# Second-layer attention scores as two stacked products a pair, laid out by way of scratch memory

## The chip, the cores and the metric

One core of one Trainium2 chip runs the whole kernel. The metric is the device time of one execution in microseconds (us); lower is better. Three runs of the kernel before took 704.35, 706.31 and 705.64 us.

## The reference

Two cross-attention layers, one after the other, on 4 batches of 1024 rows with 320 features, and a context of 64 tokens with 192 features. Cut to what matters here:

```python
# layer 1 (the second layer), 8 heads of 40 features
enc, ca = encoder_hidden_states[:, :60], encoder_hidden_states[:, 60:]
hs = _mha(hidden_states @ Wq, enc @ Wk, enc @ Wv)     # scores * 40**-0.5, softmax over 60 keys
ca_q1 = einsum('btc,th->bch', ca, Wq_ca)[:, indices]  # 4 tokens; 1024 rows picked from 192 channels
ca_hs1 = _mha(ca_q1, residual, residual)
ca_hs2 = _mha(ca_hs1 @ Wq, ca @ Wk_ca, ca @ Wv_ca)
out = (hs + ca_hs2) @ Wout + b_out + residual
```

Layer 0 is one attention with 20 heads of 16 features over the 64 tokens, an output product and a residual. The change concerns `scores` of `hs` alone: q times k for 8 heads, with the largest score of each row taken off.

## The kernel before, in words

All activations lie transposed, features on partitions and rows on columns. A batch of 1024 rows is worked in two halves of 512 columns (`s` = 0, 1). To keep float32 precision with the faster `float32r` products, a matrix is split into a high and a low part (`q1H`, `q1L`), and a product is the sum of high x high, low x high and high x low.

The program is software-pipelined by hand. Three lists of steps, `START` (lines 181 to 203), `STEADY` (204 to 235) and `LAST` (237 to 245), give one order, and every engine runs its own part of each step in that order (`run`, line 438). START works the first half of batch 0 and begins the second half; STEADY is the body of a loop of three turns; a step of it with a 1 behind its name belongs to the next batch. LAST finishes the second half of batch 3. So a second half of layer 1 (`b, 1`) is worked at the head of a turn beside layer 0's first half of the next batch; a first half of layer 1 (`b + 1, 0`) is worked at the tail of a turn beside layer 0's second half.

Ring R0 gives layer 0 three PSUM banks in turn and ring R1 three to layer 1. `wait_free`, `filled`, `wait_full` and `read` are their semaphores; `wait_read` waits until a bank's contents have been read. `products` (line 1184) is the helper in which almost all products are recorded as line 1192.

The steps of layer 1 around the change:
- `project1` (lines 773, 1028, 1310): three tiles of q, eight products each. ScalarE writes `q1H`, VectorE `q1L`. SyncE (line 547) waits for the third tile and copies the last 32 rows, which belong to the channel attention, into `GS` in three transfers.
- `naturals`, `maxima1`: transposes of the hidden rows, and q times high keys, of which VectorE takes the largest score of each row and head (line 1038), negated, into `nmax1`.
- `shift1` (lines 788, 1342): four transposes on TensorE put these maxima into 8 rows; ScalarE copies them to `nmaxT1`.
- `scores1` (lines 792, 1349): for each of four pairs of heads, TensorE adds up products of block-diagonal keys `KB1H`, `KB1L` with `q1H`, `q1L`, three for each of the five combinations of a tile and a pair, and one of `ones1` with `nmaxT1` that takes the maxima off. That is 4 + 7 + 4 + 4 = 19 products a half. ScalarE takes the exponential into `P1` (line 797).
- `sums1`, `values1`, `normalize1`, `output1`: row sums, probabilities times values into `o1`, division, output product.
- `keys1`, `tokens1` on POOL (lines 625, 639): block-diagonal keys of the next batch from `KT1`, and `CAS` from `TOK`. `load_keys1` on SyncE (line 533) loads both from scratch.

Layer 0 already uses stacked scores. Its `project0` on SyncE (line 498) moves parts of q into `QS0` by SBUF to SBUF transfers of 32 rows each: three for each of ten pairs, so 30 a half, at line 507, in the loop (in START SyncE issues 20 of them, and ScalarE's queue 10). `shift0` on SyncE (line 509) then sends the negated maxima `nmaxT0` into the same tile in three transfers. `attend0` (line 1239) multiplies `KS0` and `QS0`, one product a pair.

At the start `store_context` (line 516) writes keys, tokens and values of all batches to scratch, and `context_done` waits until they have landed.

The memory `PO1` holds `o1` (three slots of 512 columns), `P1` (four slots) and, in the channel attention, `PCA` and `P3S`.

## Time and profile before

| what | value |
|---|---|
| median of three runs | 705.64 us (704.35 to 706.31) |
| the profiled execution | 704.4 us |
| its span, first to last instruction | 702.3 us |
| mean granted TensorE clock | 0.939 of full speed |
| TensorE busy (products) | 630.0 us, 90% of the span |
| VectorE, ScalarE busy | 358.9 us (51%), 293.8 us (42%) |
| POOL busy | 95.4 us (14%) |
| DMA moved | 48.38 MB, mean 69 GB/s |

Times inside the profile are microseconds from the start of the span, ns where said. PE is TensorE's products, PEld its weight loads, DVE VectorE, ACT ScalarE, POOL GpSimd, SP SyncE; SPq is the issue of transfers by SyncE. L1192 is line 1192 of the kernel. Buffer numbers are left out of names: `nmaxT` is `nmaxT0` or `nmaxT1`, `QS` is `QS0`. A product's busy time overlaps that of the next, so its price in a row of products is the distance from start to start.

### The profile page before, as it was taken

How to read it: one execution, taken by the hardware profiler on the slowest of the kernel's cores; microseconds unless marked ns; L12 is line 12 of the kernel's file. 1: busy time of each engine (PE TensorE's matmuls, PEld its weight loads, DVE VectorE, ACT ScalarE, POOL GpSimd, SP SyncE). 2: the span in 40 equal slices, each digit the busy share in tenths (PEclk: the TensorE clock that was granted, in tenths of full speed). 3: DMA queues.
4: the chain of work that ended last, by engine and by line, in shares of the span. 5: the costliest groups of instructions: out<-in, count | busy, mean ns of one | idle time of the engine just before them, and what ended most of it. 6: DMA issues, size and time to landing. Idle time of an engine off the chain costs nothing.

```text
span 702.3 us, 10658 instructions
## 1 busy us (share of the span) xinstructions
PE 630.0 (90%) x3670; PEld 421.9 (60%) x3670; DVE 358.9 (51%) x657; ACT 293.8 (42%) x587; POOL 95.4 (14%) x78
## 2 busy tenths in 40 slices
PE   4888979999999898999999898999999988999794
PEld 2765755675566665675557566675557656664462
DVE  4646452837752445537753435446663445466403
ACT  2234426443345454543354444533354445433161
POOL 4241500050040020050040010040031010000000
PEclk9979999999989979999889979999999979999996
DMA  8946350124101331024101341015100440000002
GB/s 257 275 114 210 96 152 1 26 64 114 33 2 39 89 117 52 22 50 128 37 1 27 87 124 58 17 40 143 37 1 12 101 125 12 1 13 1 0 1 75
DMA packets 35277, 48.38 MB, mean 69 GB/s; under 512 B 13140, under 2 KB 17668, under 8 KB 35233
## 3 DMA queue, kind: packets, MB, share of 16 engines
q1 hardware_dynamic: 33024, 41.72, 22.0%
q0 software_dynamic: 1248, 4.72, 2.3%
q10 hardware_dynamic: 960, 1.31, 0.7%
q8 instruction: 33, 0.54, 0.3%
q14 instruction: 12, 0.09, 0.0%
HBM read 17.85 MB, written 9.60 MB: 39 GB/s over the span
## 4 chain that ended last, share of the span: by engine, by line
PE 67%; DVE 14%; ACT 7%; issue 6%; DMA 3%; SPq 1%; POOL 1%; ACTq 0%; DVEq 0%; POOLq 0%
PE bank L1192 48%; PE bank L1408 6%; DVE cmax L1070 3%; PE bank L1276 3%; DVE nmax L966 3%; PE bank L1136 3%; ACT recH L745 2%; DVE nmax L1038 1%; DMA X_sb<-in_xT 1%; PE bank L1235 1%; DMA QS<-nmaxT 1%; PE bank L1323 1%; PE bank L1452 1%; PE bank L1336 1%; ACT XH L702 1%
## 5 line engine op out<-in xcount | busy, mean ns | idle before, releaser
L826 ACT ACTIVATE PO<-bank 128x384 f32<-128x384 f32 x128 | 54.1, 500 | 35.1 <-PE bank L1192 34.7
L737 ACT ACTIVATE loaded_P<-bank 128x512 f32<-128x512 f32 x80 | 43.2, 600 | 54.8 <-PE bank L1192 54.5
L1070 DVE TENSOR_REDUCE cmax<-bank 128x1 f32<-128x512 f32 x96 | 59.8, 678 | 8.3 <-PE bank L1192 8.1
L966 DVE TENSOR_REDUCE nmax<-bank 128x8 f32<-128x512 f32 x64 | 40.6, 682 | 28.7 <-PE bank L1192 28.6
L652 POOL TENSOR_TENSOR XL<-X_sb,XH 128x1024 fp32r<-128x1024 f32 x8 | 19.1, 2390 | 266.3 <-ACT XH L702 266.3
L1408 PE MATMUL bank<-PO,X1N_sb 128*64 128x192 f32 x512 | 52.0, 335 | 0.0
L1192 PE MATMUL bank<-GS_sb,CAS_sb 96*128 96x512 f32 x96 | 43.5, 499 | 6.8 <-DVE cmax L1070 3.8
L1408 PEld LDWEIGHTS bank<-PO,X1N_sb 128*64 128x64 f32 x512 | 32.6, 136 | 14.3 <-issue 9.4
L1018 DVE SCALAR_TENSOR_TENSOR X_sb<-bank,bo_sb,X_sb 128x512 f32<-128x512 f32 x24 | 18.0, 749 | 41.8 <-PE bank L1192 41.7
L1192 PE MATMUL bank<-QS,KS_sb 116*128 116x512 f32 x80 | 34.3, 513 | 4.9 <-DMA QS<-nmaxT 2.6
L1192 PE MATMUL bank<-CAS_sb,GS_sb 97*128 97x384 f32 x128 | 36.6, 375 | 2.2 <-ACT PO L826 1.8
L1030 DVE TENSOR_TENSOR q1L<-bank,q1H 128x512 fp32r<-128x512 f32 x24 | 16.6, 691 | 41.8 <-ACT q1H L778 41.8
L1192 PEld LDWEIGHTS bank<-GS_sb,CAS_sb 96*128 96x128 f32 x96 | 19.7, 207 | 29.6 <-DVE cmax L1070 11.4
L1192 PE MATMUL bank<-PO,V_sb 128*128 128x512 f32 x80 | 36.4, 601 | 0.0
L745 ACT ACTIVATE recH<-rec,group_rows 128x128 fp32r<-128x128 f32 x64 | 20.4, 391 | 37.5 <-DVE rec L1044 36.4
L709 ACT CAST q0H<-bank 128x512 fp32r<-128x512 f32 x24 | 14.1, 586 | 50.2 <-PE bank L1192 50.2
L797 ACT ACTIVATE PO<-bank 128x512 f32<-128x512 f32 x32 | 19.2, 599 | 32.4 <-PE bank L1192 32.3
L1192 PE MATMUL bank<-KB0H_sb,q0H 128*128 128x512 f32 x64 | 25.9, 474 | 6.7 <-DVE nmax L966 4.1
L1192 PEld LDWEIGHTS bank<-CAS_sb,GS_sb 97*128 97x128 f32 x128 | 22.1, 188 | 15.6 <-ACT PO L826 7.7
L778 ACT CAST q1H<-bank 128x512 fp32r<-128x512 f32 x24 | 14.1, 591 | 40.1 <-PE bank L1192 40.1
L1192 PE MATMUL bank<-q0H,Wo0H 128*128 128x512 f32 x72 | 26.2, 418 | 2.9 <-ACT q0H L759 2.9
L1192 PE MATMUL bank<-XH,Wq0H 128*128 128x512 f32 x72 | 27.0, 429 | 1.8 <-issue 1.8
(172 smaller groups left out, 1278.5 us busy)
## 6 DMA issues: line engine op xcount, KB each, us to landing
QS<-q0H SPq DMA_DIRECT2D x156, 64.0 KB, 2.0
X_sb<-in_xT POOLq DMA_DIRECT2D x6, 768.0 KB, 6.6
QS<-q0L SPq DMA_DIRECT2D x64, 64.0 KB, 2.0
out_T<-x1T SPq DMA_DIRECT2D x8, 512.0 KB, 2.9
X_sb<-in_xT SPq DMA_DIRECT2D x2, 768.0 KB, 9.2
QS<-q0H ACTq DMA_DIRECT2D x20, 64.0 KB, 6.2
QS<-nmaxT SPq DMA_DIRECT2D x8, 160.0 KB
scratch_V<-early_V SPq DMA_DIRECT2D x1, 1280.0 KB, 6.3
```

What stands on the lines that cost most here:

```text
L652: nc.gpsimd.tensor_tensor(XL[:], X[:, 0:2, half(s)], XH[:, 0:2].bitcast(F32), ALU.subtract)\
L737: R0.read(nc.scalar.activation(P0[:, i], R0.bank("sT", s, i)[:], ACT.Exp, scale=SCALE0), "sT", s, i)
L745: nc.scalar.activation(recH[:, c], rec[:], ACT.Copy, scale=group_rows[:, c:c + 1]).then_inc(rec_hi, 1)
L797: R1.read(nc.scalar.activation(P1[:, p], R1.bank("sT", s, p)[:], ACT.Exp, scale=SCALE1), "sT", s, p)
L826: R1.read(nc.scalar.activation(PCA[:, n % CSLOTS], R1.bank("csT", p, kt)[:, 0:PC], ACT.Exp, scale=SCALE1), "csT", p, kt)
L966: R0.read(nc.vector.tensor_reduce(nmax0[:, qt, 8 * t:8 * t + 8], R0.bank("max", s, qt, t)[:].rearrange("p (h k) -> p h k", k=NK), axis=AX. ...
L1018: R0.read(nc.vector.scalar_tensor_tensor(x, R0.bank("wo", s, t)[:], bo0[:, t:t + 1], x, ALU.add, ALU.add), "wo", s, t)
L1070: R1.read(nc.vector.tensor_reduce(cmax2[:, m, s:s + 1], R1.bank("cmax", m, s)[:], axis=AX.X, op=ALU.max), "cmax", m, s)
L1136: last = nc.tensor.matmul(bank[4 + n % 4][0:rows, 0:cols], lhsT, rhs, start=(i == 0), stop=(i == len(parts) - 1))
L1192: last = nc.tensor.matmul(ring.bank(*name)[0:rows, 0:cols], lhsT, rhs, start=(i == 0), stop=(i == len(parts) - 1))
L1276: last = nc.tensor.matmul(sums0[32 * c:32 * c + 32, 0:P], OH0[:, p], P0[:, p, P * c:P * c + P], start=(p == 0), stop=(p == PAIRS0 - 1))
L1408: last = nc.tensor.matmul(sums1[64 * i:64 * i + 64, 0:C], X1N[:, kt, head:head + 64], PCA[:, n % CSLOTS, C * i:C * i + C], start=(kt == 0) ...
```

## The change

Layer 1's scores get layer 0's form. For each head there is a stack of 121 rows: 40 rows of high keys, 40 of high keys again, 40 of low keys and one of ones (`KS1`), against 40 rows of high q, 40 of low q, 40 of high q and one of negated maxima (`QS1`). A pair of heads is then two products that add up, one for each head, 8 a half.

Rows of q have to move to other partitions for that. After each tile of `project1` SyncE stores the high and the low part in scratch `Q1`, six transfers a half. A new step `stack1` waits until they have landed, and until the memory is free, and loads the three segments of `QS1` back, 40 partitions x 8 heads x 512 columns each. `shift1` on SyncE sends `nmaxT1` into row 120. `QS1` takes the memory of `PO1`, and the probabilities of a pair are written over the first of its two heads. The keys come from scratch `KH1` in six transfers a batch, into `KS1`, which is cleared and given its ones once at the start. `KB1L`, `ones1` and their work go.

In the order, `stack1` stands behind the third `project1` or ahead of `shift1`; in START three parts of `attend0` are moved ahead of `scores1`, in the loop's second halves two parts of `maxima0`, and in LAST one part of `channel_maxima`. The diff, cut to its core:

```diff
+
+SEG1 = [slice(D1 * i, D1 * i + D1) for i in range(3)]
+SHIFT1 = slice(3 * D1, 3 * D1 + 1)
...
-         ("maxima1", 0, 0, 3), ("shift1", 0, 0), ("scores1", 0, 0, 0),
-         ("scores1", 0, 0, 1), ("scores1", 0, 0, 2), ("attend0", 0, 1, 0), ("scores1", 0, 0, 3), ("attend0", 0, 1, 1),
-         ("sums1", 0, 0), ("reciprocals1", 0, 0), ("attend0", 0, 1, 2), ("values1", 0, 0), ("attend0", 0, 1, 3),
+         ("maxima1", 0, 0, 3), ("stack1", 0, 0), ("shift1", 0, 0), ("attend0", 0, 1, 0), ("attend0", 0, 1, 1), ("attend0", 0, 1, 2),
+         ("scores1", 0, 0, 0), ("scores1", 0, 0, 1), ("scores1", 0, 0, 2), ("scores1", 0, 0, 3), ("attend0", 0, 1, 3),
+         ("sums1", 0, 0), ("reciprocals1", 0, 0), ("values1", 0, 0),
...
-          ("project1", 0, 1, 1), ("split0", 1, 0), ("blocks0", 1), ("project1", 0, 1, 2), ("naturals", 0, 1, 0),
+          ("project1", 0, 1, 1), ("split0", 1, 0), ("blocks0", 1), ("project1", 0, 1, 2), ("stack1", 0, 1), ("naturals", 0, 1, 0),
...
-          ("maxima1", 0, 1, 3), ("project0", 1, 0, 2), ("shift1", 0, 1), ("scores1", 0, 1, 0), ("scores1", 0, 1, 1),
-          ("scores1", 0, 1, 2), ("scores1", 0, 1, 3), ("maxima0", 1, 0, 0), ("maxima0", 1, 0, 1),
+          ("maxima1", 0, 1, 3), ("project0", 1, 0, 2), ("shift1", 0, 1), ("maxima0", 1, 0, 0), ("maxima0", 1, 0, 1),
+          ("scores1", 0, 1, 0), ("scores1", 0, 1, 1), ("scores1", 0, 1, 2), ("scores1", 0, 1, 3),
...
-          ("project1", 1, 0, 2), ("naturals", 1, 0, 0), ("attend0", 1, 1, 4), ("reciprocals0", 1, 1),
+          ("project1", 1, 0, 2), ("stack1", 1, 0), ("naturals", 1, 0, 0), ("attend0", 1, 1, 4), ("reciprocals0", 1, 1),
...
-LAST = [("handover", 1), ("project1", 1, 0), ("project1", 1, 1), ("project1", 1, 2), ("naturals", 1, 0), ("naturals", 1, 1),
+LAST = [("handover", 1), ("project1", 1, 0), ("project1", 1, 1), ("project1", 1, 2), ("stack1", 1), ("naturals", 1, 0), ("naturals", 1, 1),
         ("naturals", 1, 2), ("naturals", 1, 3), ("maxima1", 1, 0), ("maxima1", 1, 1), ("maxima1", 1, 2), ("maxima1", 1, 3),
-        ("channel_maxima", 0), ("shift1", 1), ("channel_maxima", 1), ("scores1", 1, 0), ("channel_maxima", 2),
+        ("channel_maxima", 0), ("shift1", 1), ("channel_maxima", 1), ("channel_maxima", 2), ("scores1", 1, 0),
...
+        KS1 = sb("KS1_sb", [P, H1, 2, NK], F32R)
...
-        PO = sb("PO1", [P, (3 + PAIRS1) * HALF])
-        o1 = PO[:, 0:3 * HALF].rearrange("p (t n) -> p t n", t=3)
-        P1 = PO[:, 3 * HALF:].rearrange("p (t n) -> p t n", t=PAIRS1)
...
+        QS1 = loaded("QS1", "PO1", [P, H1, HALF])
+        PO = home["PO1"][:].rearrange("p n c -> p (n c)")
+        slots = home["PO1"][:].rearrange("p (n two) c -> p two n c", two=2)
+        P1, o1 = slots[:, 0], slots[:, 1, 0:3]
...
+                sp.dma_start(scr["KT"][1, :, 0], kT[1][0][:].bitcast(F32)).then_inc(stored, 16)
                 for part in range(2):
-                    sp.dma_start(scr["KT"][1, :, part], kT[1][part][:].bitcast(F32)).then_inc(stored, 16)
+                    for t in range(3):
+                        sp.dma_start(scr["KH1"][part, TILE1 * t:TILE1 * t + ROWS1[t]],
+                                     kT[1][part][0:ROWS1[t], :, t].bitcast(F32)).then_inc(stored, 16)
...
-                if not isinstance(b, int):
-                    sp.wait_ge(blocks1_ready, b * 7)
-                sp.dma_start(KT1[:], keys_of(b, 1)).then_inc(keys1_here, 16)
+                if isinstance(b, int):
+                    sp.wait_ge(cleared, 3 + H1)
+                else:
+                    sp.wait_ge(blocks1_ready, b * 4)
+                    R1.wait_full(sp, b - 1, "sT", 1, PAIRS1 - 1)
+                sp.dma_start(KT1[:], keys_of(b, 1)[:, 0]).then_inc(keys1_here, 16)
                 sp.dma_start(TOK[:], scratch("TOK", b)).then_inc(keys1_here, 16)
+                for seg, part in zip(SEG1, (0, 0, 1)):
+                    for i in range(2):
+                        k = scr["KH1"][part, :, bass.ds(b, 1)].rearrange("(p i r) o k -> r i p (o k)", i=2, r=D1)[:, i]
+                        sp.dma_start(KS1[seg, i:H1:2, i].bitcast(F32), k).then_inc(stacked_keys, 16)
...
+                R1.wait_read(sp, b, "q", s, t)
+                for part, x in enumerate((q1H, q1L)):
+                    sp.dma_start(scr["Q1"][part, TILE1 * t:TILE1 * t + ROWS1[t]], x[0:ROWS1[t], t].bitcast(F32))\
+                        .then_inc(stack1_out, 16)
                 if t < 2:
                     return
 
-                R1.wait_read(sp, b, "q", s, 2)
                 for seg, src in enumerate((q1H, q1L, q1H)):
                     sp.dma_start(GS[HT * seg:HT * seg + HT, half(s)].bitcast(F32),
                                  src[96:P, 2].bitcast(F32)).then_inc(gs_here, 16)
+
+            def stack1(b, s):
+                u = b * 2 + s
+                R1.wait_before(sp, b, s, "wo", 0, 2)
+                sp.wait_ge(stack1_out, u * 96 + 96)
+                for seg, part in zip(SEG1, (0, 1, 0)):
+                    sp.dma_start(QS1[seg].bitcast(F32), scr["Q1"][part].rearrange("(h r) c -> r h c", h=H1))\
+                        .then_inc(stack1_here, 16)
+
+            def shift1(b, s):
+                R1.wait_read(sp, b, "maxT", s)
+                sp.dma_start(QS1[SHIFT1].bitcast(F32), nmaxT1[:].bitcast(F32)).then_inc(shift1_here, 16)
...
-                for i, (dst, x, y) in enumerate(key_blocks(KB1H, KT1[:, 0], mKB1, tiles1)
-                                                + key_blocks(KB1L, KT1[:, 1], mKB1, tiles1)):
+                for i, (dst, x, y) in enumerate(key_blocks(KB1H, KT1, mKB1, tiles1)):
                     nc.gpsimd.tensor_tensor(dst, x, y, ALU.mult).then_inc(blocks1_ready, 1)
-                    pool.wait_ge(blocks1_ready, b * 7 + (i + 1))
+                    pool.wait_ge(blocks1_ready, b * 4 + (i + 1))
...
-                    nc.scalar.copy(ones1[:], home["ones1"][:]).then_inc(tables_ready, 1)
...
-                R1.read(nc.scalar.copy(nmaxT1[0:H1], R1.bank("maxT", s)[0:H1]), "maxT", s)
+                R1.read(nc.scalar.copy(nmaxT1[:], R1.bank("maxT", s)[0:H1]), "maxT", s)
...
+                for tile, value in ((home["ones0"][96:P], 0.0), (KS1[:].bitcast(F32), 0.0),
                                     (GS[96:97].bitcast(F32), 1.0)):
                     nc.vector.memset(tile, value).then_inc(cleared, 1)
+                dve.wait_ge(cleared, 3)
+                for h in range(H1):
+                    nc.vector.memset(KS1[96:P, h, h % 2, 0:K1].bitcast(F32), 1.0).then_inc(cleared, 1)
...
-                    pe.wait_ge(blocks1_ready, b * 7 + 6)
-                    R1.wait_read(pe, b, "maxT", s)
-                parts = []
-                for i, (t, pair) in enumerate(COMBOS):
-                    if pair == p:
-                        kh = KB1H[:, 2 * i:2 * i + 2].rearrange("p h k -> p (h k)")
-                        kl = KB1L[:, 2 * i:2 * i + 2].rearrange("p h k -> p (h k)")
-                        parts += [(kh, q1H[:, t]), (kh, q1L[:, t]), (kl, q1H[:, t])]
-                products(R1, b, ("sT", s, p), P, parts + [(ones1[:, p], nmaxT1[:])])
+                    u = b * 2 + s
+                    pe.wait_ge(stacked_keys, b * 96 + 96)
+                    pe.wait_ge(stack1_here, u * 48 + 48)
+                    pe.wait_ge(shift1_here, u * 16 + 16)
+                products(R1, b, ("sT", s, p), P, [(KS1[0:SHIFT1.stop, h].rearrange("r i k -> r (i k)"), QS1[0:SHIFT1.stop, h])
+                                                  for h in (2 * p, 2 * p + 1)])
```

## Rows read from the trace of the kernel before

**Rows 1.** The page's chain of waits: share of the span by engine.

```profile
PE 67%; DVE 14%; ACT 7%; issue 6%; DMA 3%; SPq 1%; POOL 1%; ACTq 0%; DVEq 0%; POOLq 0%
```

**Rows 2.** Groups by line and shape: the products that go; count | busy us, mean ns.

```profile
L1192 PE MATMUL bank<-q1H,KB1H_sb 128*128 128x512 f32 x40 | 16.7, 418 | 5.7 <-issue 2.8 <-ACT nmaxT L790 2.1 <-ACT PO L797 0.7
...
L1192 PE MATMUL bank<-q1H,KB1L_sb 128*128 128x512 f32 x40 | 15.8, 395 | 0.0
L1192 PE MATMUL bank<-q1L,KB1H_sb 128*128 128x512 f32 x40 | 15.7, 393 | 0.0
...
L1192 PE MATMUL bank<-nmaxT,ones_sb 128*128 128x512 f32 x32 | 12.6, 395 | 0.0
```

**Rows 3.** TensorE's timeline, a second half: start us, duration us, line, operation.

```profile
154.68 0.50 PE L1192 MATMUL bank<-q1H,KB1H_sb 128*128 128x512 f32 x1 [0.70 <-ACT nmaxT L790]
...
158.96 0.39 PE L1192 MATMUL bank<-nmaxT,ones_sb 128*128 128x512 f32 x1
...
161.57 1.10 PE L1192 MATMUL bank<-KB0H_sb,q0H 128*128 128x512 f32 x2
...
176.08 0.72 PE L1192 MATMUL bank<-QS,KS_sb 116*128 116x512 f32 x2 [0.37 <-DMA QS<-nmaxT]
```

**Rows 4.** SyncE's timeline there: start us, duration us, line.

```profile
146.88 0.59 SPq L553 DMA_DIRECT2D GS_sb<-q1H  x1
150.92 0.51 SPq L507 DMA_DIRECT2D QS<-q0H  x1
...
166.07 4.39 SPq L507 DMA_DIRECT2D QS<-q0H  x7
173.46 2.55 SPq L512 DMA_DIRECT2D QS<-nmaxT  x3
```

**Rows 5.** Line L507's transfers: issue to landing.

```profile
DMA to landing us min/median/max: 1.9/2.0/7.9
```

**Rows 6.** Stretches: us, busy by engine, clock, DMA share, GB/s.

```profile
15.00:20.00 5.00, 3.03 (x8) 1.83 (x7) 0.00 (x0) 0.00 (x0) 4.58 (x7) 1.00 1.04 408
...
165.00:170.00 5.00, 5.00 (x43) 2.60 (x42) 4.45 (x9) 0.94 (x4) 0.00 (x0) 1.00 0.40 100
...
400.00:405.00 5.00, 3.35 (x28) 2.63 (x27) 1.85 (x6) 1.86 (x6) 0.00 (x0) 1.00 0.20 48
405.00:410.00 5.00, 4.63 (x9) 2.35 (x10) 2.15 (x9) 3.41 (x7) 1.38 (x1) 0.50 0.24 50
```

**Rows 7.** SyncE's timeline in the start.

```profile
77.62 0.43 SPq L545 DMA_DIRECT2D VW_sb<-scratch_VW  x1
82.49 0.65 SPq L507 DMA_DIRECT2D QS<-q0H  x1
...
99.03 2.56 SPq L512 DMA_DIRECT2D QS<-nmaxT  x3
```

**Rows 8.** Waits of SyncE's queue: us in total, times, longest.

```profile
SPq L523 <- DVE early_VW L945: 6.4, 1, 6.4
```

**Rows 9.** TensorE's timeline in the start: sums, values, next attention part.

```profile
109.77 1.08 PE L1373 MATMUL bank<-PO,OH_sb 128*32 128x128 f32 x32 [0.22 <-ACT PO L797]
...
111.35 4.46 PE L1192 MATMUL bank<-PO,V_sb 128*128 128x512 f32 x10
...
116.21 2.39 PE L1276 MATMUL bank<-loaded_P,OH_sb 128*32 128x128 f32 x80
```

**Rows 10.** TensorE's timeline, a first half in the loop.

```profile
274.23 0.60 PE L1346 MATMUL bank<-ident_sb,nmax 128*8 128x128 f32 x4 [0.61 <-DVE nmax L1038]
...
282.81 1.08 PE L1373 MATMUL bank<-PO,OH_sb 128*32 128x128 f32 x32 [0.76 <-ACT PO L797]
```

**Rows 11.** SyncE's timeline there.

```profile
264.04 0.58 SPq L553 DMA_DIRECT2D GS_sb<-q1H  x1
```

**Rows 12.** SyncE's timeline, the last half.

```profile
626.90 0.59 SPq L553 DMA_DIRECT2D GS_sb<-q1H  x1
```

**Rows 13.** TensorE's timeline, the last half.

```profile
639.35 1.08 PE L1373 MATMUL bank<-PO,OH_sb 128*32 128x128 f32 x32 [0.21 <-ACT PO L797]
```

More of the change, by code:

```diff
@@ L256 @@
          ("values", ("Wq1T", "Wv1", "mV1", "W2", "tok")),
-         ("second", ("W1", "ones1", "mKB1", "mCAS", "OH1", "E1", "bo1", "EX")))
+         ("second", ("W1", "mKB1", "mCAS", "OH1", "E1", "bo1", "EX")))
 LOADS_OF = LOADS[0:6], LOADS[6:8], LOADS[8:]
@@ L369, in layers @@
         hsT = o1[:, 0:2, 0:3 * CH].rearrange("p c (t n) -> p c t n", t=3)
-        m3, s3, r3 = sb("m3", [CH, 2, H1]), sb("s3", [CH, 2, H1]), sb("r3", [CH, 2, H1])
-        d3, e3, p3 = sb("d3", [CH, 2, H1, T]), sb("e3", [CH, 2, H1, T]), sb("p3", [CH, 2, H1, T])
+        m3, s3 = sb("m3", [CH, 2, H1]), sb("s3", [CH, 2, H1])
+        r3 = m3
+        d3, e3 = sb("d3", [CH, 2, H1, T]), sb("e3", [CH, 2, H1, T])
+        p3 = d3
         P3 = sb("P3", [CH, 2, 3, HT], F32R)
@@ L386, in layers @@
         mask_ready, shift_ready = sem("mask_ready"), sem("shift_ready")
+        stacked_keys, stack1_out, stack1_here, shift1_here = (
+            sem(k) for k in ("stacked_keys", "stack1_out", "stack1_here", "shift1_here"))
         pack0_here, pack1_here, keys1_here, blocks0_ready, blocks1_ready = (
@@ L474, in load_first @@
                             continue
-                        if k in ("ones0", "ones1"):
-                            sp.wait_ge(cleared, 2)
-                        dst = home[k][SHIFT] if k == "ones0" else home[k][0:H1] if k == "ones1" else home[k][:]
+                        if k == "ones0":
+                            sp.wait_ge(cleared, 1)
+                        dst = home[k][SHIFT] if k == "ones0" else home[k][:]
                         sp.dma_start(dst, a[k]).then_inc(here[group], 16)
@@ L646, in tokens1 @@
                     .then_inc(blocks1_ready, 1)
-                pool.wait_ge(blocks1_ready, b * 7 + 7)
+                pool.wait_ge(blocks1_ready, b * 4 + 4)
             def split0(b, s):
@@ L874, in clear @@
             def clear():
-                for tile, value in ((home["ones0"][96:P], 0.0), (home["ones1"][:], 0.0), (nmaxT1[:].bitcast(F32), 0.0),
+                for tile, value in ((home["ones0"][96:P], 0.0), (KS1[:].bitcast(F32), 0.0),
                                     (GS[96:97].bitcast(F32), 1.0)):
                     nc.vector.memset(tile, value).then_inc(cleared, 1)
+                dve.wait_ge(cleared, 3)
+                for h in range(H1):
+                    nc.vector.memset(KS1[96:P, h, h % 2, 0:K1].bitcast(F32), 1.0).then_inc(cleared, 1)
                 nc.vector.memset(group_rows[:], 0.0).then_inc(rows_set, 1)
@@ L1481, in program @@
     scr = {k: nc.dram_tensor(f"scratch_{k}", [B] + s, F32, kind="Internal").ap() for k, s in shapes.items()}
+    scr["KH1"] = nc.dram_tensor("scratch_KH1", [2, F, B, NK], F32, kind="Internal").ap()
+    scr["Q1"] = nc.dram_tensor("scratch_Q1", [2, F, HALF], F32, kind="Internal").ap()
     scr["KT"] = nc.dram_tensor("scratch_KT", [2, P, 2, B, 3, NK], F32, kind="Internal").ap()
```

24 lines of the change are left out of this document (11 added, 13 removed).

## The prediction

> **What bounds it now.** I read the chain of waits first: 67% of the span is TensorE's own work and 3% DMA [rows 1], so a product taken off TensorE is worth its issue interval wherever nothing else is late. The groups by line and shape show what goes: the second layer's scores are 40 + 40 + 40 + 32 = 152 products [rows 2], 19 for each of 8 half-batches. Their mean of 0.40 us is not the price, since products overlap: in TensorE's timeline the 19 of one half-batch start between 154.68 and 158.96 [rows 3], 18 intervals in 4.28 us, 0.238 us each. After the change there are 8, so 11 x 0.238 = 2.6 us go per half-batch and 88 x 0.238 = 20.9 us in all, at most. Then I read SyncE's queue, because the change puts its new transfers there. The reader is to see that SyncE is a serial engine: from 150.92 to 170.46 it does nothing but issue layer 0's 30 stacking transfers, one per 0.63 us [rows 4] (15 rows of one or two issues lie between the two shown).
>
> **The change by steps.** Four places differ: the start (0,0), the second halves inside the loop (three times), the first halves inside the loop (three times), and the last half.
>
> *Second halves in the loop.* The order of all engines is one list, and in it the new step that sends the row maxima to QS1 stands behind `project0` of the next batch. On TensorE that is harmless; on SyncE it is behind all 30 stacking issues. SyncE after: its layer-1 block ended its last issue near 147.5 [rows 4]; two more store issues of this tile at 0.63 us make it 148.7 (the four of the earlier tiles fall in its idle time before). The stack step waits for the stores to land, 2.0 us after issue by the nearest row [rows 5], which is 149 or little later; three issues bring it to 151.0, and the 30 issues, that started at 150.92 before, end at 170.6. Only then is the maxima transfer issued. In the same queue layer 0's transfer of that kind starts its issue at 173.46 [rows 4] and TensorE gets on at 176.08 [rows 3]: 2.6 us. So it lands at 173.2, and TensorE, in order, stands at its first score product from about 158 (the two moved parts of layer 0's maxima done) until then. Before, that product started at 154.68 behind a wait of 0.70. Queued behind it are the rest of layer 0's maxima, the sums, the values and everything after; VectorE and ScalarE get nothing to do either. After 15 us of nothing the clock will be down: in this trace it stood at 0.50 in 405 to 410 after a stretch with only 3.35 of 5 us busy [rows 6]. Eight products at half rate, 0.43 us, end at 176.6; at full rate, 0.24, at 175.1. The point they must reach is the third part of the maxima, at 161.57 before [rows 3]. That is +15.0 or +13.5. I take **+15**, as the wait is far longer than the gap ahead of 405. Ends: +12.5 if the maxima transfer lands a microsecond sooner than the nearest row, +18 if the 2 MB in the queue slow the issues. Nothing downstream gives it back: the stages that follow are chains of the same engines in the same order. Three times, for batches 0 to 2: **+45**.
>
> *Stack transfers.* Three of 40 rows x 8 heads x 2 KB are 3 x 655 KB = 1.97 MB. No row has one. Bounds on their rate: 408 GB/s in 15 to 20 with all engines busy (share 1.04) [rows 6], 4.8 us; 100 GB/s in 165 to 170, where one 64 KB transfer follows another [rows 6], 20 us. That stretch has a share of 0.40, so full engines would give 250 GB/s, 7.9 us: I take this, as it is the same kind of line (2 KB), plus 2.0 to land: 9.9 us.
>
> *Start.* SyncE's six added key loads (3.8 us) fall between 78.05 and 82.49, where it waits for layer 0's query [rows 7]; the five added stores of keys fall in the 6.4 us that it waits for VectorE [rows 8]. Both cost nothing, and up to 3 us if a landing is late there. Six stores (3.8 us), however, come ahead of layer 0's maxima transfers, and the stack behind them: issue from 99.03 to 101.6 [rows 7] becomes 102 to 105, less what the two engines' waits leave, so the stack starts at about 104 and lands at 114. TensorE has finished the three attention parts moved ahead by 108 and waits. Then 8 products (1.9), the last two score products of layer 0 (0.5), the last exponential and the sums (1.3; the sums alone 1.08) and the values, 4.46: 122. The next attention part started at 116.21 [rows 9]: **+6**, ends +3 and +11 by the bounds above.
>
> *First halves in the loop.* Nothing is moved between the transposes and the scores. Transposes end at 274.83 [rows 10], ScalarE's copy takes 0.6, the transfer 2.6: 278.0. The stack is issued behind the block that ends with 264.04 + 0.6 [rows 11] and two stores, at about 266.3, and lands at 276.2, just covered. Then 8 products and the 8 of `output0` between them: 3.8 us, 281.8, and the last exponential, 282.8. The sums started at 282.81 [rows 10]. So the saving pays for the new wait and no more. The longer gap can cost clock; ends 0 and +5, I take **+1.5**, three times 4.5.
>
> *Last half.* The stack is issued at about 629, after the block that ends with 626.90 [rows 12], moved by 1.3, and the landing, and lands at 638.9; six maxima products cover until 634. Eight products, six of the maxima between them, and the exponential: 643.0 against 639.35 [rows 13], **+3.5**, ends 0 and +9.
>
> POOL's blocks of low key parts and ScalarE's table copy that go are in nobody's way (POOL has 1% of the chain [rows 1]): 0. SyncE's two other new waits, for the layer's last output ahead of the stack and for the last scores ahead of the key loads, end on work that lies before them in every engine's order, with layer 0's stage between: 0.
>
> Sum: 45 + 6 + 4.5 + 3.5 = **+59**. The profiled execution took 704.4 us, with a span of 702.3, 1.2 below the median of 705.64 and inside the runs' spread: 704.4 + 59 = 763.4, and 764 against the median.
>
> **A rule against the rows.** The row says that issuing costs 0.63 us a transfer, and 19.5 us for thirty [rows 4]. The Trainium skill, page "DMA: Bandwidth & Descriptors", section "Issuing engines are not separate DMA queues", says that the time the sequencer takes to start a DMA is usually small next to the DMA itself. Here it is not: a landing takes 2.0 us and the queue of issues ten times that. By the rule the maxima transfer would not be held up and the sum would be the first rival's.
>
> **Rivals.** *Every transfer is covered (faster).* Place: SyncE's queue ahead of the second halves' maxima transfer. If that lands before the moved maxima parts are through, 158, each second half gains 2.6 instead of losing 15; with the stack at 408 GB/s the start loses 2.5, the last half 0.5, the first halves nothing: 704.4 - 7.8 + 3 = 700. If all waits were covered everywhere, 684. For it: 20.9 us of products do go. Against it: thirty issues in the rows; it takes 15 us less in that queue. 0.05.
>
> *The stack uses only part of the DMA engines.* At 250 GB/s x 10/16, 1.97 MB take 12.6, not 7.9. Start +10.5, first halves +4.5 each, last +8, and layer 0's stacking waits behind the stack, +17.5 each: 704.4 + 10.5 + 13.5 + 8 + 52.5 = 789. For it: the outer extent is 40 rows where every transfer shown has a multiple of 16. Against it: the rate per engine in 15 to 20 was higher. 0.13. The Trainium skill, same page, section "Why a DMA increments its semaphore by 16 and not by 1", has such a rule: the outer extent's largest divisor up to 16 is the number of engines, which is ten for 40.
>
> *The clock stays low long after each wait.* In 405 to 410 the low clock filled five whole microseconds [rows 6]; ten at half rate in a stage bound by TensorE are 5 us a time: +15, 779. Against it: the stage behind the wait has VectorE's maxima in it, which hide some. 0.12.
>
> **Numbers.** Forecast 0.70 (its own range 745 to 782). The range 742 to 796 takes in both slower rivals, with some clock on top of the slower one, and the low ends of all terms together (+37.5, +3, 0, 0: 745); left out are the faster rival, 0.05, and tails. A measurement of this kernel can tell 0.3%, 2.1 us, from no change: faster 0.05, same 0.02, slower 0.93.
>
> **What would show it.** Right: in each loop turn a wait of some 15 us of TensorE ahead of the second half's first score product, ended by a DMA into QS1 from nmaxT; in SyncE's queue that transfer issued right behind 30 stacking issues; 64 products on KS1 and QS1; start-to-start 0.24 when the clock is up. Wrong: that transfer issued within 2 us of ScalarE's copy; a wait named by the scratch transfers rather than by nmaxT in the second halves; a wait under 10 us; a granted clock at 1.00 behind it.

## The result and the profile after

The changed kernel takes **792.31 us** (median of four runs, 789.45 to 798.66) against 705.97 us for the kernel before in the same comparison (704.35 to 707.57): a ratio of 1.126, 95% interval 1.119 to 1.133. It is slower by 86 us; the forecast was 764, range 742 to 796. The profiled execution took 789.45 us with a span of 787.8 and a granted clock of 0.881; before, 0.939. Ratios here and below leave out executions over 1.5% longer than the fastest of the same kernel.

First the page's chain of waits, by engine and by line, and the page's group of all products into which QS and KS go (busy us, mean ns | idle time ahead of them):

```profile
PE 53%; DMA 13%; DVE 11%; SPq 10%; ACT 7%; issue 5%; ACTq 0%; DVEq 0%
PE bank L1228 38%; SPq L517 7%; PE bank L1441 6%; DMA QS<-nmaxT 5%; DMA QS<-scratch_Q 5%; DVE cmax L1106 3%; PE bank L1172 3%; DMA scratch_Q<-q1L 2%; PE bank L1312 2%; DVE nmax L1002 2%; ACT recH L778 1%; PE bank L1271 1%; PE bank L1485 1%;
...
L1228 PE MATMUL bank<-QS,KS_sb 116*128 116x512 f32 (+1 forms) x144 | 60.5, 534 | 107.3 <-DMA QS<-nmaxT 77.8
```

Against [rows 1] TensorE's share falls from 67% to 53%, that of DMA rises from 3% to 13% and that of SyncE's issues from 1% to 10%. The 152 products of [rows 2] have become 64 of the 144 in the last line; of the 107.3 us of idle time in that line, 100.5 stand ahead of the first score product of the eight halves.

**Second halves in the loop.** TensorE's timeline of the first turn: the transposes of the maxima, the eight score products, the sums.

```profile
165.28 0.60 PE L1382 MATMUL bank<-ident_sb,nmax 128*8 128x128 f32 x4
...
186.46 3.78 PE L1228 MATMUL bank<-QS,KS_sb 121*128 121x512 f32 x8 [17.58 <-DMA QS<-nmaxT]
...
193.08 1.08 PE L1406 MATMUL bank<-loaded_PO,OH_sb 128*32 128x128 f32 x32
```

SyncE's timeline of the same stretch; line 584 is the stack, 517 layer 0's stacking, 589 the row of maxima:

```profile
160.33 1.33 SPq L584 DMA_DIRECT2D QS<-scratch_Q  x3
162.81 0.51 SPq L517 DMA_DIRECT2D QS<-q0H  x1
...
171.27 1.76 SPq L517 DMA_DIRECT2D QS<-q0L  x1
...
179.65 4.39 SPq L517 DMA_DIRECT2D QS<-q0H  x7
184.16 0.69 SPq L589 DMA_DIRECT2D QS<-nmaxT  x1
```

Stretches (columns as in [rows 6]):

```profile
165.00:170.00 5.00, 2.81 (x12) 1.31 (x11) 3.87 (x7) 1.05 (x2) 1.30 (x2) 1.00 0.89 232
170.00:175.00 5.00, 0.00 (x0) 0.00 (x0) 0.06 (x1) 0.00 (x0) 0.00 (x0) 0.51 0.98 189
...
185.00:190.00 5.00, 3.54 (x8) 2.84 (x9) 0.00 (x0) 1.76 (x3) 0.00 (x0) 0.50 0.02 4
190.00:195.00 5.00, 4.90 (x45) 3.05 (x44) 4.29 (x8) 0.62 (x2) 0.00 (x0) 0.94 0.00 0
```

The reader is to see one order in two views: SyncE issues thirty stacking transfers from 162.81 to 184.04, of which one takes 1.76 us where [rows 4] have 0.63; only then the row of maxima; TensorE starts 2.3 us after that issue. Its clock is at 0.50 by then, and eight products take 3.78 us. By the semaphore events in the trace (the marks by which transfers tell that they have landed) the stack's last landing is at 179.10, so it had been there for 7 us.

**First halves in the loop**, first turn: TensorE, then SyncE (line 570 is the last store of the tile).

```profile
302.21 0.60 PE L1382 MATMUL bank<-ident_sb,nmax 128*8 128x128 f32 x4 [0.62 <-DVE nmax L1074]
312.77 1.19 PE L1228 MATMUL bank<-QS,KS_sb 121*128 121x512 f32 x2 [9.95 <-DMA QS<-scratch_Q]
...
319.42 1.08 PE L1406 MATMUL bank<-loaded_PO,OH_sb 128*32 128x128 f32 x32 [0.81 <-ACT loaded_PO L830]
```

```profile
291.09 1.52 SPq L570 DMA_DIRECT2D scratch_Q<-q1L  x1
...
297.89 1.19 SPq L584 DMA_DIRECT2D QS<-scratch_Q  x3
303.45 0.70 SPq L589 DMA_DIRECT2D QS<-nmaxT  x1
```

Here the wait is named by the stack itself: 14.9 us from its first issue to the first product. In the last half it is the same distance (703.50 to 718.36). The wait there is named by the row of maxima, issued behind the stack in the same queue; the events put its last landing at 718.11 and the stack's at 717.94:

```profile
705.45 0.60 PE L1382 MATMUL bank<-ident_sb,nmax 128*8 128x128 f32 x4
...
718.36 2.04 PE L1228 MATMUL bank<-QS,KS_sb 121*128 121x512 f32 x4 [9.76 <-DMA QS<-nmaxT]
...
724.55 1.08 PE L1406 MATMUL bank<-loaded_PO,OH_sb 128*32 128x128 f32 x32
```

```profile
703.50 1.18 SPq L584 DMA_DIRECT2D QS<-scratch_Q  x3
```

**Start.** TensorE up to the next attention part, which answers to [rows 9]; SyncE's stack; and a stretch in which nothing but the stack moves:

```profile
100.09 0.60 PE L1382 MATMUL bank<-ident_sb,nmax 128*8 128x128 f32 x4 [1.14 <-DVE nmax L1074]
...
118.17 4.46 PE L1228 MATMUL bank<-QS,KS_sb 121*128 121x512 f32 x10 [11.83 <-DMA QS<-nmaxT]
...
128.11 2.16 PE L1312 MATMUL bank<-loaded_P,OH_sb 128*32 128x128 f32 x70
```

```profile
102.35 2.15 SPq L584 DMA_DIRECT2D QS<-scratch_Q  x3
```

```profile
110.00:115.00 5.00, 0.00 (x0) 0.00 (x0) 0.00 (x0) 0.00 (x0) 0.00 (x0) 0.50 0.66 195
```

**Where the time went.** The distance from the transposes of the maxima to a fixed point behind the scores (the sums; in the start the next attention part) was read at all eight places in both traces:

| place | before, us | after, us | more, us | forecast |
|---|---|---|---|---|
| start | 14.83 | 28.02 | 13.2 | 6 |
| second halves, three turns | 11.60, 11.60, 11.61 | 27.80, 27.89, 27.01 | 47.9 | 45 |
| first halves, three turns | 8.58, 8.60, 8.59 | 17.21, 16.95, 13.59 | 22.0 | 4.5 |
| last half | 9.84 | 19.10 | 9.3 | 3.5 |
| sum | | | 92.4 | 59 |

The spans differ by 85.5, so 6.9 us came back between these places; 7.3 of that lies between the sums of the second halves and the transposes of the first halves in turns two and three (109.96 and 110.22 us before, 106.3 and 106.6 after). The second turn, before and after (columns as in [rows 6]):

```profile
324.41:434.37 109.96, 102.88 (x663) 66.97 (x662) 60.21 (x107) 51.05 (x111) 11.43 (x10) 0.91 0.22 60
```

```profile
377.49:483.79 106.30, 97.98 (x663) 62.92 (x662) 59.73 (x107) 50.90 (x111) 9.14 (x7) 0.97 0.27 73
```

The same products ran, at a higher granted clock. Before, the clock was at 0.50 for 20.5 us of this stretch and 17.1 of the third turn's, after for 6.8 us of each; in the first turn it was 17.1 us in both kernels, and the stretches are equally long (109.25 and 109.13). Why the clock fell less often was not tested.

### The profile page after: what moved, and what is told of

Read it like the earlier page. It is cut to its first block, busy times and chain, and to the rows that moved or that the text cites. A ratio compares the mean times of both kernels' runs of the same rounds, so it can differ in the third digit from the quotient of the medians.

```text
span 787.8 us, 10622 instructions
## 1 busy us (share of the span) xinstructions
PE 615.6 (78%) x3582; PEld 408.9 (52%) x3582; DVE 360.4 (46%) x664; ACT 292.3 (37%) x586; POOL 87.0 (11%) x66
## 4 chain that ended last, share of the span: by engine, by line
PE 53%; DMA 13%; DVE 11%; SPq 10%; ACT 7%; issue 5%; ACTq 0%; DVEq 0%
PE bank L1228 38%; SPq L517 7%; PE bank L1441 6%; DMA QS<-nmaxT 5%; DMA QS<-scratch_Q 5%; DVE cmax L1106 3%; PE bank L1172 3%; DMA scratch_Q<-q1L 2%; PE bank L1312 2%; DVE nmax L1002 2%; ACT recH L778 1%; PE bank L1271 1%; PE bank L1485 1%; ACT q1H L811 1%; ACT loaded_P L770 1%
## 5 line engine op out<-in xcount | busy, mean ns | idle before, releaser
L1228 PE MATMUL bank<-QS,KS_sb 116*128 116x512 f32 (+1 forms) x144 | 60.5, 534 | 107.3 <-DMA QS<-nmaxT 77.8
L1228 PEld LDWEIGHTS bank<-QS,KS_sb 116*128 116x128 f32 (+1 forms) x144 | 34.0, 249 | 124.8 <-DMA QS<-nmaxT 63.4
L830 ACT ACTIVATE loaded_PO<-bank 128x512 f32<-128x512 f32 x32 | 18.5, 597 | 130.9 <-PE bank L1228 130.9
L859 ACT ACTIVATE loaded_PO<-bank 128x384 f32<-128x384 f32 x128 | 54.0, 500 | 35.2 <-PE bank L1228 34.8
L1441 PE MATMUL bank<-loaded_PO,X1N_sb 128*64 128x192 f32 x512 | 52.0, 335 | 0.0
L1441 PEld LDWEIGHTS bank<-loaded_PO,X1N_sb 128*64 128x64 f32 x512 | 32.6, 136 | 14.3 <-issue 9.4
L1228 PE MATMUL bank<-loaded_PO,V_sb 128*128 128x512 f32 x80 | 36.5, 602 | 0.0
L778 ACT ACTIVATE recH<-rec,group_rows 128x128 fp32r<-128x128 f32 x64 | 20.4, 392 | 29.2 <-DVE rec L1080 28.1
L1228 PE MATMUL bank<-q0H,Wo0H 128*128 128x512 f32 x72 | 28.1, 446 | 2.9 <-ACT q0H L792 2.9
L1228 PEld LDWEIGHTS bank<-CAS_sb,GS_sb 97*128 97x128 f32 x128 | 22.1, 188 | 15.5 <-ACT loaded_PO L859 7.7
```

What stands on the lines that cost most here:

```text
L778: nc.scalar.activation(recH[:, c], rec[:], ACT.Copy, scale=group_rows[:, c:c + 1]).then_inc(rec_hi, 1)
L830: R1.read(nc.scalar.activation(P1[:, p], R1.bank("sT", s, p)[:], ACT.Exp, scale=SCALE1), "sT", s, p)
L859: R1.read(nc.scalar.activation(PCA[:, n % CSLOTS], R1.bank("csT", p, kt)[:, 0:PC], ACT.Exp, scale=SCALE1), "csT", p, kt)
L1228: last = nc.tensor.matmul(ring.bank(*name)[0:rows, 0:cols], lhsT, rhs, start=(i == 0), stop=(i == len(parts) - 1))
L1441: last = nc.tensor.matmul(sums1[64 * i:64 * i + 64, 0:C], X1N[:, kt, head:head + 64], PCA[:, n % CSLOTS, C * i:C * i + C], start=(kt == 0) ...
```

## The experiments

Ratios are to the kernel before, run on the same chip in the same comparison (medians of 700 to 703 us); the changed kernel's is 1.126. All edits are made to the changed kernel. Distances are those of the table above, from the transposes to the sums.

**1. The row of maxima by ScalarE's queue** (second halves only).

```
 def shift1(b, s):              # SyncE
     R1.wait_read(sp, b, "maxT", s)
+    if s:
+        return
...
 def shift1(b, s):              # ScalarE, behind its copy
...
+    if s:
+        R1.wait_read(act, b, "maxT", s)
+        act.dma_start(QS1[SHIFT1].bitcast(F32), nmaxT1[:].bitcast(F32)).then_inc(shift1_here, 16)
```

> The transfer of the row of maxima of the second halves (three in the loop and the last one) is issued by ScalarE, behind its own copy; SyncE keeps its wait for that copy and issues nothing for it. Queue theory: the wait of 17 to 18 us ahead of the first score product of the second halves is SyncE's issue order, so it now ends where the stack has landed, some 14 us after the stack's issue, 11 to 12 us earlier in each: 34 to 37 us less, 755 to 758 us, with the start and the first halves unchanged. Rival, the size of the stack sets that wait: second halves as they were, 792 us give or take 2.

773.44 us, ratio 1.103 (1.094 to 1.111). Second halves came down from 27.8, 27.9, 27.0 to 22.1, 20.3, 20.7, by 19.6 in all, a little over half of the 11 to 12 each that were expected. TensorE there, with the end of the wait; SyncE's stack; ScalarE's issue:

```profile
168.08 0.60 PE L1387 MATMUL bank<-ident_sb,nmax 128*8 128x128 f32 x4
...
183.17 3.75 PE L1233 MATMUL bank<-QS,KS_sb 121*128 121x512 f32 x8 [11.64 <-DMA QS<-scratch_Q]
```

```profile
163.16 1.30 SPq L584 DMA_DIRECT2D QS<-scratch_Q  x3
```

```profile
169.36 1.33 ACTq L828 DMA_DIRECT2D QS<-nmaxT  x1
```

The row of maxima is now issued at 169.36, and the wait has another name: the stack, 20.0 us behind its issue. So the queue's order was the last of the waits in the changed kernel, as forecast, but the next one ended 5.7 to 7.6 us ahead of it and not 12: both theories hold a part. The edit moves the last half's row as well, and there nothing changed (19.3 us, 19.1 before the edit), with the wait now named by the stack: in the last half the stack alone sets it.

**2. Input load held back.** Both runs keep the edit of experiment 1. In second halves GpSimd's load of the next input (768 KB) is issued 6 us behind the stack. A first try moved its step down the list:

```
-("maxima1", 0, 1, 0), ("load_x", 1, 1),
+("maxima1", 0, 1, 0),
...
-("values1", 0, 1), ("channel_maxima", 0, 2),
+("values1", 0, 1), ("load_x", 1, 1), ("channel_maxima", 0, 2),
```

> As the run with the row of maxima issued by ScalarE, and beside that GpSimd's load of the next half's input (768 KB, issued some 6 us behind the stack in the second halves) is moved behind the second layer's value products. There the wait for the stack ended 19 to 20 us after the stack's issue, where the start's takes 13.5. Theory: the input load takes 5 of these 6 us, since both go over the same engines at the same time: 10 to 15 us less over three second halves, 758 to 764 us. Rival, the stacking transfers of the first layer (30 of 64 KB, in the same queue) slow the stack and not the input load: 0 to 1 us each, 770 to 776 us.

775.38 us, ratio 1.110 (1.100 to 1.120), second halves 21.1, 20.4, 19.9. The load was still issued 6 us behind the stack (173.87 and 168.03), as GpSimd has nothing between the two places that it would wait for: the run says nothing on the question. A wait does it, with the step back in its old place:

```
 def load_x(b, s):              # GpSimd
...
+    if s:
+        R1.wait_read(pool, b - 1, "sT", 1, PAIRS1 - 1)
     pool.dma_start(X[:, :, half(s)], ...)
```

> As the run with the row of maxima issued by ScalarE; beside that GpSimd issues the load of the next half's input only when ScalarE has read the last score bank of the second half (a wait, since moving the step in the list left the load where it was). Theory: of the 19 to 20 us from the stack's issue to the end of the wait in second halves, against 13.5 at the start, the input load takes some 4 to 5: the wait ends 3 to 5 us earlier in each of three second halves, 758 to 766 us. Rival, the thirty stacking transfers of the first layer slow the stack by themselves: 0 to 1 us each, 770 to 777 us.

767.75 us, ratio 1.099 (1.087 to 1.111). The medians alone, 773.44 and 767.75, could not tell it: the intervals overlap. The places can: second halves are at 17.9, 17.8, 17.9, that is 4.2, 2.5 and 2.8 less than in experiment 1, against 3 to 5 expected; the time is 2 us above the expected range. GpSimd's and TensorE's timelines:

```profile
182.99 0.81 POOL L632 DMA_DIRECT2D X_sb<-in_xT  x1 [16.34 <-ACT loaded_PO L837]
```

```profile
177.93 3.75 PE L1235 MATMUL bank<-QS,KS_sb 121*128 121x512 f32 x8 [8.07 <-DMA QS<-scratch_Q]
```

The stack, issued at 161.51, is there 16.4 us later, against 20.0 with the input load beside it and 14.9 to 15.8 where it is alone. So, taken off one after the other, of the 16 us more in a second half some 6.5 are the order of SyncE's queue and 3.2 the input load. The other 6.3 stand behind a wait that the stack still names, with eight products at 3.75 us. What the thirty stacking transfers take of that was not tested by a run; in this trace the stack's last landing is 15.9 to 16.2 us behind its first issue beside them, and 14.5 to 14.8 in the first halves and the last half.

**3. 32 and 8 rows.**

```
-sp.dma_start(QS1[seg].bitcast(F32), q).then_inc(stack1_here, 16)
+for i, j in ((0, 32), (32, D1)):
+    sp.dma_start(QS1[seg.start + i:seg.start + j].bitcast(F32), q[i:j]).then_inc(stack1_here, 16)
```

> Each of the three transfers of the stack is cut into one of 32 rows and one of 8. Theory: the stack of 40 rows has 10 of the 16 DMA engines and takes 13.8 us to its landing; 32 rows on all 16 and 8 on 8 bring that to about 11, so the start, the first halves and the last half come down by 2 to 3 us each (five places, 10 to 15 us), while the second halves in the loop gain nothing and pay three more issues on SyncE (up to 2 us each): 778 to 788 us. Rival, the bytes alone set the landing whatever the rows are: no gain anywhere, 792 to 798 us.

820.35 us, ratio 1.165 (1.155 to 1.175): neither theory. Every place grew: first halves 20.1, 19.8, 16.9, last half 22.5, second halves 31.2 to 31.5. A stretch of the start's stack, and the wait behind it:

```profile
110.00:115.00 5.00, 0.00 (x0) 0.00 (x0) 0.00 (x0) 0.00 (x0) 0.00 (x0) 0.50 1.05 154
```

```profile
124.15 3.96 PE L1229 MATMUL bank<-QS,KS_sb 121*128 121x512 f32 x10 [15.22 <-DMA QS<-nmaxT]
```

The share rises from 0.66 to 1.05. The semaphore that the stack raises tells the same: in the changed kernel the trace has 264 events for 24 transfers, one at each issue and ten at each landing; here it has 600 for 48, sixteen landings for a piece of 32 rows, and one event at the issue and eight landings for a piece of 8. And yet from the stack's first issue to the first product it takes 19.2 us (104.93 to 124.15) instead of 15.8, and in the first halves the last landing comes 17.3 to 17.5 us behind the first issue instead of 14.6 or 14.7. Ten engines out of sixteen is how the stack looks, not what holds it.

**4. What sets the stack's rate?** Two kernels run once each, and one run four times. The parts of scratch exchanged (this one's scores are not those of the reference):

```
-for seg, part in zip(SEG1, (0, 1, 0)):
+for seg, part in zip(SEG1, (1, 0, 1)):
```

> The three transfers read the other part of scratch each (low, high, low in place of high, low, high); sizes, places and issue order stay, and the scores are not those of the reference. Theory of the landing place: the middle transfer is still the fast one (thirds at about 137, 233, 137 GB/s behind the start's stack), time as the changed kernel's. Rival, the part of scratch that is read sets the pace: the first and last go at 233 and the middle at 137 GB/s, the stack lands 2 us earlier and the whole takes some 8 us less.

The transfers in another order:

```
-for seg, part in zip(SEG1, (0, 1, 0)):
+for seg, part in ((SEG1[1], 1), (SEG1[0], 0), (SEG1[2], 0)):
```

> The three transfers of the stack are issued in another order: the one to partitions 40 to 79 first, then 0 to 39, then 80 to 119; what is read and where it lands stays. Theory of the landing place: the fast stretch (above 200 GB/s) moves to the front of the stack at the start of the program, with the slow ones (some 140) behind it; the time stays that of the changed kernel, 787 to 800 us. Rival, it is the second transfer in a row of three that is fast, whatever its place: the fast stretch stays in the middle.

799.88 and 796.57 us, one run each. What tells them apart is the rate within the stack, cleanest in the last turn's first half, where no other load runs: the bytes moved in 40 equal slices of 16 us, 0.4 us each, from 0.1 us ahead of the stack's issue, in the view of the transfers. The changed kernel:

```profile
GB/s 128 138 51 67 56 108 184 251 154 138 118 133 118 138 118 128 133 236 246 256 256 256 246 251 210 154 102 143 113 118 138 113 143 77 31 0 0 0 0 0
```

Parts exchanged:

```profile
GB/s 82 82 41 128 56 51 92 220 256 184 118 138 118 123 123 123 128 215 256 251 246 256 241 241 184 154 138 123 138 123 133 123 138 82 15 0 0 0 0 41
```

Middle first:

```profile
GB/s 16 0 36 92 92 36 123 215 256 256 246 241 169 113 200 256 195 123 133 133 123 138 118 143 154 236 128 128 133 128 138 128 128 102 72 36 10 0 0 0
```

In the changed kernel some 125 GB/s, then eight slices of 250, then 125 again, while the share stays near 0.66: each transfer's ten engines run at half the rate in the first and the third. The landings agree: the last of each transfer comes 7.2, 9.7 and 14.7 us behind the first issue, so the middle one takes 2.5 us and the third 5.0; with the parts exchanged 7.3, 10.1 and 14.7; with the middle first 5.8, 10.4 and 15.1. With the parts exchanged the long fast stretch stays in the middle, so it is not what is read; with the middle transfer first it comes at the front and two slow ones follow, so it is not the position in the row either. The rate goes with the partitions where the rows land. (Short peaks of one to three slices where a transfer to the outer partitions begins stand in all three and are not explained.) The Trainium skill, page "SBUF — State Buffer", section "Door 1: The DMA port swizzle (why `[64,N]` ≈ `[32,N]`)", says that the rate of a DMA depends on how many of 16 ports its partitions reach, and that partitions 32 apart in the same half share a port. An estimate by that page: partitions 0 to 39 and 80 to 119 load two ports twice, 40 to 79 reach ten ports once, so the outer two take twice as long. The three runs agree with that ratio, and experiment 3 with its sign: by the same estimate a piece of 32 rows and one of 8, one behind the other, take no less than the 40 rows did, and in the middle twice as long. That is 2.5 us more by the landings, and 2.6 to 2.9 were measured in the first halves. The ports themselves no run here shows.

The timed run lets the first transfer run beside the other two:

```
 def stack1(b, s):              # SyncE
-    for seg, part in zip(SEG1, (0, 1, 0)):
+    for seg, part in list(zip(SEG1, (0, 1, 0)))[1:]:
...
+def first_segment(b, s):       # ScalarE; at the start in stack1, else behind the third of naturals
+    R1.wait_before(act, b, s, "wo", 0, 2)
+    act.wait_ge(stack1_out, u * 96 + 96)
+    act.dma_start(QS1[SEG1[0]].bitcast(F32), scr["Q1"][0]...).then_inc(stack1_here, 16)
```

> The first of the three transfers of the stack (partitions 0 to 39) is issued by ScalarE instead of SyncE, so that it runs beside the other two instead of ahead of them; nothing else changes. Theory of the landing place: a transfer of 40 rows to partitions 0 to 39 or 80 to 119 is held at some 137 GB/s, and one to 40 to 79 goes at 233 GB/s, by where the rows land and not by the ten engines; two at once then overlap and the stack lands 9 to 10.5 us after its issue instead of 13.5: start, first halves and last half 3 to 5 us less each (five places), second halves in the loop 0 to 1: 768 to 780 us. Rivals, ten engines at a fixed rate each, or the reads from scratch: the same bytes over the same engines take as long in any order, 788 to 797 us.

792.96 us, ratio 1.131 (1.126 to 1.137): no gain in the total, which lies in the range of the rivals. But the transfers do overlap: in the first halves of the first two turns the stack's last landing is 11.3 and 11.4 us behind the first issue instead of 14.6 and 14.7, and 13.3 in the third. The places did come down, first halves to 12.9, 13.0, 12.7, the last to 15.9, the second halves to 25.3, 25.4, 24.1, together with the start 20.7 us. Between the sums and the next transposes every stretch grew, by 1.3 to 5.3 us and 21.7 in all: ScalarE, in order, now waits for the stores to land, with the first layer's copies behind:

```profile
ACT X1N_sb L817 <- DMA scratch_Q<-q1L: 9.2, 4, 2.6
```

That is 9.2 us in four waits. That the rest of the 21.7 comes of the same waits is likely and not shown.

**5. Stack by tile.** Heads 0 to 2 are loaded once their rows are in scratch, then 3 to 5, and only heads 6 and 7 (a quarter of the bytes) where the stack stood.

```
 def project1(b, s, t):         # SyncE, behind the two stores
...
+    if t:
+        stack_tile(b, s, t - 1)
...
+def stack_tile(b, s, t):
+    sp.wait_ge(stack1_outs[t], u * 32 + 32)
+    for seg, part in zip(SEG1, (0, 1, 0)):
+        sp.dma_start(QS1[seg, h].bitcast(F32), q).then_inc(stack1_here, 16)   # heads of tile t
```

> The stack is laid tile by tile: three transfers for heads 0 to 2 once their rows have landed in scratch, three for heads 3 to 5, and only those for heads 6 and 7 (a quarter of the bytes) where all three stood before. Size theory: start 8 to 9 us less, first halves 5 to 8 less each, last half 8 less, second halves in the loop 0 to 2 less each since SyncE still issues the row of maxima behind the thirty stacking transfers: 750 to 762 us. Rival, the way through scratch (two stores, their landing of 7 us, then the loads) is what those places wait for and not the bytes: half of that gain or less, 772 to 785 us.

793.31 us, ratio 1.127 (1.117 to 1.137): no gain, neither theory. The first halves fell to 9.8, 10.2, 9.9 and the last half to 10.4, near what the size theory said. TensorE's waits show where it went:

```profile
302.07 2.83 PE L1379 MATMUL bank<-KB1H_sb,q1H 128*128 128x192 f32 x12 [3.69 <-DMA VW_sb<-scratch_VW]
...
718.13 1.22 PE L1235 MATMUL bank<-GS_sb,CAS_sb 96*128 96x512 f32 x2 [11.41 <-DMA GS_sb<-q1H]
```

The same bytes are sent earlier, and what is issued behind them is now late: the values' weights by 3.69, the channel's rows by 11.41 (2.12 in the changed kernel), and at the start the first layer's row of maxima by 9.77. In the second halves (30.5, 29.6, 29.5) the second layer's row is later than in the changed kernel too. The stack holds the queue for as long as before.

**6. Towards a version that beats both.** Tiles as above with heads 6 and 7 straight from the projected rows, and the row of maxima by ScalarE:

```
+for h in range(2):             # SyncE, project1 of the third tile
+    for seg, x in zip(SEG1, (q1H, q1L, q1H)):
+        sp.dma_start(QS1[seg, 6 + h].bitcast(F32), x[D1 * h:D1 * h + D1, 2].bitcast(F32)).then_inc(stack1_here, 16)
```

> Both together, and the last two heads without scratch: tiles 0 and 1 by way of scratch as soon as they have landed, heads 6 and 7 by six transfers straight from the projected rows, the second halves' row of maxima issued by ScalarE. If all the waits for transfers ahead of the first score products go (12 to 13 us at the start, 17.5 in each of three second halves, 6.5 to 10 in three first halves, 10 in the last half, 102 us in all), 690 us; with 3 us left in each half 710 us. Theory: 688 to 712 us. Rival, SyncE's added issues (twelve transfers instead of three ahead of the thirty stacking ones) push the stacking of the first layer out by 6 us and a wait there takes the place of the one removed: 712 to 735 us.

747.50 us, ratio 1.062 (1.054 to 1.069): above both ranges. Left are 10.4 at the start (for the first layer's row of maxima), 5 to 6 in each second half, 8.9 in three waits for the values' weights, and 12.8 for the channel's rows. Then tiles in the loop only, all through scratch, and more work ahead of the scores:

```
-("attend0", 0, 1, 2), ("scores1", 0, 0, 0), ...
+("attend0", 0, 1, 2), ("attend0", 0, 1, 3), ... ("attend0", 0, 1, 6), ("scores1", 0, 0, 0), ...
...
-("final", 0, 1), ("project1", 1, 0, 0),
+("final", 0, 1), ("load1", 1), ("project1", 1, 0, 0),
```

> In the loop the stack is laid tile by tile (the last tile behind its own stores); at the start and in the last half as before it, but all at the step where it stood; ScalarE issues the row of maxima of the second halves; and the score products are moved behind more of the other work (at the start behind the first layer's value products, in second halves behind two more steps of the first layer's maxima, in first halves behind a second output projection, in the last half behind two more channel steps), with the loads of the keys and values of the turn ahead of the first halves' projection. 690 us with no wait for transfers left, and what stays of them by the rows so far: start 2 to 6 us, second halves 2 to 5 each, first halves 0 to 4 each, last half 0 to 4: 698 to 727 us. Rival, the moved work only changes the place of the same wait, which is set by the transfer queue: 735 to 750 us.

730.48 us (719.07 to 734.02): one of the four runs lies in the range of 698 to 727 and three 2 to 7 us above it, none in the rival's. With the input load's step moved and two more channel steps ahead of the last half's scores:

> As the run with tiles and order, and beside that the input load moved in the same way, and in the last half the score products behind two more channel steps. Theory: second halves 2 to 4 us less each, last half 3 to 5 less: 712 to 722 us. Rival, the waits that are left (2 to 5 us each) are the chain of copy, issue and landing of the row of maxima, which no order of loads shortens: 726 to 733 us.

728.55 us, ratio 1.039 (1.032 to 1.047), in the rival's range; but the input load stayed where it was, as in experiment 2, so the run does not bear the rival's reason out. With the wait:

> As the run with order and the input load later, with the same wait ahead of the input load. Theory: second halves 2 to 4 us less each and nothing else, 715 to 722 us, still slower than the kernel before. Rival, what is left there is the stack's own time behind the stores and beside the stacking transfers: 726 to 733 us.

720.25 us (718.94 to 722.21), ratio 1.028 (1.019 to 1.038), inside the expectation and the best of all, and still slower than the kernel before. TensorE's waits on the stack and the rows of maxima of both layers:

```profile
PE bank L1243 <- DMA QS<-nmaxT: 10.4, 9, 3.9
PE bank L1243 <- DMA QS<-scratch_Q: 10.0, 5, 2.7
```

Of the first line 5.7 us stand ahead of the second layer's score products (3.92 at the start, 1.79 in one second half); the other 4.7 are the first layer's own, 2.6 in the kernel before. An estimate: without the 15.7 us ahead of the second layer's scores the profiled 721.12 would be 705.4, against 701.01 for the kernel before. It leaves out what the clock costs behind these waits, where eight score products took 3.4 to 3.8 us in six of the eight places and 2.1 in two. No version was found that keeps the 20.9 us of products as a gain.

## Why the prediction came out as it did

*Products.* 152 became 64, at 0.23 start to start when the clock is up (six take 1.56 us); at the clock of 0.50 behind a wait eight take 3.78. This held.

*Second halves, +45 forecast, +47.9 measured.* The mechanism was named rightly: thirty issues ahead of the row of maxima, a wait of 17 to 18 us named by it, the clock at 0.50. What the argument missed is how near the next wait stood. It had the stack landed some 10 us after its issue and so well ahead; it landed 18.2 to 19.1 us after in the changed kernel, and in experiment 1 TensorE gets on 20 us after. Undoing the queue's order gives back 6.5 of the 16, not 15. The size was right for the kernel as changed; as a guide to what to mend it was too simple.

*Stack transfer, 9.9 us forecast, 14.9 measured: the step that failed.* It was sized from another stretch's rate, raised to full engines (250 GB/s); the stack had ten engines a transfer, and two of its three transfers went at half that rate. The same five microseconds come back in every place where the stack is last. First halves: the forecast had the stack land 1.8 us ahead of the row of maxima, so 5.0 more of landing put the first product 3.2 us later, and the products behind the wait took 1.8 longer (clock 0.51 in 312 to 317). In the first two turns 3.6 come on top, since the stack's issue stood 4.3 us ahead of the transposes instead of 7.9: it waited for the last store, issued 6.8 us ahead of it at 291.09, beside the next input load (the DMA share in 290 to 295 was 0.90), where the forecast had 2.0 for a landing. 3.2 + 1.8 + 3.6 is the measured 8.6; the third turn, without that load, has 5.0. Last half: the first product 3.5 later, and 2 for score products at half clock. Start: 4.2 later, 1.7 for the clock, and 1.3 that the place was reached sooner. These three terms were 14 and measured 44.5; start and last half fell outside their ends (11 and 9), the first halves of two turns outside theirs (5).

*The rivals.* The one on ten engines gives 789 and comes nearest in time, and ten landings a transfer at a share of 0.66 are its mark. The rule that the prediction cites from the Trainium skill, page "DMA: Bandwidth & Descriptors", section "Why a DMA increments its semaphore by 16 and not by 1", ten engines for 40 rows, agrees with both. But what it made of the count fell: with sixteen and eight engines in turn the stack took longer (experiment 3). That its 12.6 us with 2.0 to land meet the 14.5 to 14.7 that were measured is luck: the transfers went at 125, 250 and 125 GB/s and not at one rate. That every transfer is covered did not come about. A low clock of ten microseconds behind each wait did not show: 0.50 until 190, 0.94 in the next five.

*The sum.* 59 forecast, 85.5 measured: 92.4 at the four places less 6.9 given back elsewhere. The 6.9 go with the higher clock in turns two and three, for which the prediction had no term. The sum is 28 us short, and the time lies in the range only because it reached to the slower rival and some clock on top.

## What to carry to other kernels

When products are traded for transfers, price the transfers as a chain: the stores' landing, the load's own duration, and every issue ahead of it in the same queue; and ask for each what is late next when it is mended. A transfer sent earlier is no gain while the queue it is sent on stays as full: it makes the ones behind it late. A step that moves in a list moves nothing on an engine that has no work between the two places.

## What the runs showed of the hardware

At the start the same 1.97 MB took 15.8 us from first issue to use with ten landings a transfer (share 0.66), and 19.2 us in pieces with sixteen and eight (share 1.05): a fuller share was no faster transfer. Within one stack the rate doubled and halved (125, 250, 125 GB/s) at an unchanged share, by the partitions where the rows land. Two loads from different queues, the stack and the input's 768 KB, slowed the stack from 16.4 to 20.0 us.
